# A transformer block on one core: setup rebuilt, token pairs on a partition, weights padded to 128 or 96 rows, images copied by ScalarE

### Which function is being tuned?

```python
# 1. GroupNorm of each image over 32 groups of 3 channels, then shifted-window attention
#    (8 x 8 windows, shift 4, 12 heads of 8), cosine scores, learned position bias:
table = sign(t) * log2(|t| + 1) / 3                      # 15 x 15 relative positions
bias  = 16 * sigmoid(relu(table @ cpb_w1.T + b1) @ cpb_w2.T)   # 225 positions x 12 heads
attn  = softmax(qn @ kn.T * scale + bias[relative position] + mask) ; x = x + attn @ v @ proj
# 2. LayerNorm over channels, then attention over bands of 16 tokens (6 heads of 16) ; x = x + gate * ...
# 3. LayerNorm, then a mixture of 4 experts (96 -> 384 -> 96, gelu), the top 2 weighted ; x = x + ...
```

### What does the change do?

Eight edits, all in how data is laid out and in the setup:

1. `token_pairs`: partition p of image b holds tokens 2p and 2p+1 (768 contiguous bytes in DRAM), where it held tokens p and 128+p (384 bytes each). The load of x, the store of the output, the permutation matrices and the places to which transposes write follow from it. The setup transposes write every other column of PSUM; the second attention's output transposes write columns 128 apart in turn; the copy to `xnT` of the second attention (L946) writes every other column.
2. The four attention weights are padded to 128 rows on the host, and the gate vector is a column of `w_proj1`; VectorE's fills of their last rows, and SP's wait for these, are gone. `w1` comes as 96 rows and 1 row, and carries the gating weights and `b2` as columns.
3. The shifted copies of the bias table are made by VectorE in one instruction over overlapping windows (`cpb_x`, 12 x 960), stored by one DMA from SP; the write of `cpb_t`, and the eight DRAM-to-DRAM copies, are gone. The eight loads of `bias_f` stay. A mirrored identity (`turned`) undoes the order of rows.
4. ACT copies the images from PSUM; VectorE takes the statistics from `xT_all`. The bank is free after ACT's copy alone.
5. The identity casts, `twice_ident`, the masks and the head scales are done between the statistics; of the variance's instructions one is merged.
6. The one-row fills of `moe_hi` and `moe_lo`, and those of `moe_xT`, are gone: `moe_xn` has a 97th column of ones, which is transposed with the rest, so that TensorE's transposes, ACT's copies and VectorE's subtraction of the expert inputs cover 97 rows.
7. SP loads `w_qkv0` and `w_proj0` ahead of the second attention's weights.
8. `experts_loaded` counts one load in place of three.

```diff
+def token_pairs(tokens):
+    return tokens.rearrange("b h w c -> (b h w) c").rearrange("(b p i) c -> p b (i c)", p=P, i=PER_IMAGE)
...
     def load_bias(eng, which):
-        eng.wait_ge(col_stored, 16 * WIN)
+        eng.wait_ge(col_stored, 16)
...
     def sync_program(sp):
         sp.dma_start(perm[:], a["permutations"]).then_inc(perm_loaded, 16)
...
-            sp.dma_start(x_all[:, part, :], xv[:, part, :]).then_inc(x_loaded[i], 16)
-        sp.wait_ge(weights_padded, 4)
-        sp.dma_start(s["w_qkv"][1][0:K1, :], a["w_qkv1"]).then_inc(w_qkv1_loaded, 16)
-        sp.dma_start(s["w_qkv"][0][0:K1, :], a["w_qkv0"]).then_inc(weights_loaded, 16)
-        sp.dma_start(s["w_proj"][0][0:K1, :], a["w_proj0"]).then_inc(weights_loaded, 16)
-        sp.dma_start(s["w_proj"][1][0:K1, :], a["w_proj1"]).then_inc(w_proj1_loaded, 16)
-        sp.dma_start(s["gate_vec"][:], a["gate_vec"]).then_inc(w_proj1_loaded, 16)
-        store_columns(sp, range(0, WIN // 2))
+            sp.dma_start(x_pairs[:, part, :], xv[:, part, :]).then_inc(x_loaded[i], 16)
+        sp.dma_start(s["w_qkv"][0][:], a["w_qkv0"]).then_inc(weights_loaded, 16)
+        sp.dma_start(s["w_proj"][0][:], a["w_proj0"]).then_inc(weights_loaded, 16)
+        sp.dma_start(s["w_qkv"][1][:], a["w_qkv1"]).then_inc(w_qkv1_loaded, 16)
+        sp.dma_start(s["w_proj_gate"][:], a["w_proj1"]).then_inc(w_proj1_loaded, 16)
+        sp.wait_ge(cpb_table, 1)
+        sp.dma_start(col_dram.ap(), cpb_x[:].rearrange("h i r c -> h i (r c)")).then_inc(col_stored, 16)
         load_bias(sp, range(WIN))
-        sp.dma_start(s["w1"][:], a["w1"]).then_inc(s["w1_loaded"], 16)
+        sp.dma_start(s["w1"][0:C, :], a["w1"][0:C]).then_inc(s["w1_loaded"], 16)
+        sp.dma_start(s["w1"][C:K1, :], a["w1"][C:K1]).then_inc(s["w1_loaded"], 16)
         sp.dma_start(s["w2"][:], a["w2"]).then_inc(s["w2_loaded"], 16)
-        sp.dma_start(s["w_gate"][:], a["w_gate"]).then_inc(s["experts_loaded"], 16)
-        sp.dma_start(s["b2_cols"][:], a["b2"]).then_inc(s["experts_loaded"], 16)
...
     def gpsimd_program(pool):
-        nc.gpsimd.memset(s["moe_hi"][C:K1, :, :].bitcast(F32), 1.0).then_inc(set_once, 1)
-        nc.gpsimd.memset(s["moe_lo"][C:K1, :, :].bitcast(F32), 0.0).then_inc(set_once, 1)
+        for k in range(2):
+            nc.gpsimd.memset(s["moe_xn"][k][:, :, C:K1], 1.0).then_inc(set_once, 1)
...
     def scalar_program(act):
-        act.wait_ge(cpb_table, 1)
-        act.dma_start(rel_dram.ap(), cpb_t[:]).then_inc(rel_stored, 16)
-        store_columns(act, range(WIN // 2, WIN))
-        act.wait_ge(scale_step, 1)
-        nc.scalar.activation(logit[:], logit[:], ACT.Exp).then_inc(scale_step, 1)
+        for b in range(B):
+            if b == 12:
+                act.wait_ge(scale_step, 1)
+                nc.scalar.activation(logit[:], logit[:], ACT.Exp).then_inc(scale_step, 1)
+            act.wait_ge(xT_ready, b + 1)
+            nc.scalar.activation(xT_all[:, b, :], bank[b % 2][0:C, 0:T], ACT.Copy).then_inc(xT_copied, 1)
...
     def tensor_program(pe):
             if b >= 2:
                 pe.wait_ge(xT_copied, b - 1)
-                pe.wait_ge(stats_ready, b - 1)
...
+            places = bank[b % 2][0:C, 0:T].rearrange("c (j i) -> c i j", i=PER_IMAGE)
+            for i in range(PER_IMAGE):
+                last = pe.transpose(places[:, i, :], x_all[:, 2 * b + i, :], perm[:, 1, :])
...
     def vector_program(v):
-        v.tensor_scalar(cpb_t[:], cpb_t[:], 16.0, None, ALU.mult).then_inc(cpb_table, 1)
-        for b in range(B):
-            v.wait_ge(xT_ready, b + 1)
-            nc.vector.tensor_copy(xT_all[:, b, :], bank[b % 2][0:C, 0:T]).then_inc(xT_copied, 1)
-            nc.vector.bn_stats(stats[:, b, :], bank[b % 2][0:C, 0:T]).then_inc(stats_ready, 1)
+        windows = bass.AP(tensor=whole.tensor, offset=whole.offset,
+                          ap=[list(whole.ap[0]), [1, WIN], [side, side], [1, WIN]])
+        v.tensor_scalar(cpb_x[:], windows, 16.0, None, ALU.mult).then_inc(cpb_table, 1)
+        def statistics(images):
+            for b in images:
+                v.wait_ge(xT_copied, b + 1)
+                nc.vector.bn_stats(stats[:, b, :], xT_all[:, b, :]).then_inc(stats_ready, 1)
+        ...  # ident_bf, ident_h, twice_ident
+        statistics(range(0, 4))
+        ...  # masks, logit (scale_step 1)
+        statistics(range(4, 14))
+        ...  # wait scale_step 2, head_scale, inv_scale2
+        statistics(range(14, B))
...
     # second attention: transposes of the output, copy of the input
-                pe.transpose(to[:, 0:P], o_tm[:, 0, :], ident)
-                last = pe.transpose(to[:, P:T], o_tm[:, 1, :], ident)
+                pairs_of = to.rearrange("c (i k j) -> c k j i", i=PER_IMAGE, k=PER_IMAGE)
+                pe.transpose(pairs_of[:, 0], o_tm[:, 0, :], ident)
+                last = pe.transpose(pairs_of[:, 1], o_tm[:, 1, :], ident)
-            v.tensor_copy(xnT[0:C, halo:].rearrange("c (i t) -> c i t", i=PER_IMAGE),
+            v.tensor_copy(xnT[0:C, halo:].rearrange("c (t i) -> c i t", i=PER_IMAGE),
...
     # experts
-    xn = [sb(f"moe_xn{k}", [P, CT, C]) for k in range(2)]
+    xn = s["moe_xn"]                                      # [P, CT, K1]
-            last = pe.transpose(x_bank[c][0:C, j * P:(j + 1) * P], xn[c % 2][:, j, :], ident)
+            last = pe.transpose(x_bank[c][0:K1, j * P:(j + 1) * P], xn[c % 2][:, j, :], ident)
-            last = vector.tensor_scalar(xn[c % 2][:, j, :], x_all[:, u, :], s["ln_mean"][:, u:u + 1],
+            last = vector.tensor_scalar(xn[c % 2][:, j, 0:C], x_all[:, u, :], s["ln_mean"][:, u:u + 1],
```

More of the change, by code:

```diff
@@ L89, in build @@
         moe_hi, moe_lo = (sb("moe_" + n, [K1, CHUNKS, CHUNK], F32R) for n in ("hi", "lo"))
+        moe_xn = [sb(f"moe_xn{k}", [P, CT, K1]) for k in range(2)]
         moe_xT = [sb(f"moe_xT{k}", [K1, CHUNK]) for k in range(2)]
@@ L258, in loads_and_tables @@
     side = 2 * WIN - 1
[L260 to L265, removed]
     def load_bias(eng, which):
[L269 to L270 removed]
+        eng.wait_ge(col_stored, 16)
+        cols = col_dram.ap().rearrange("h i x -> i h x")
@@ L371, in vector_program @@
     def vector_program(v):
-        for w in (*s["w_qkv"], *s["w_proj"]):
-            v.memset(w[C:P, :], 0.0).then_inc(weights_padded, 1)
         v.memset(ones97[:], 1.0)
-        for k in range(2):
-            v.memset(s["moe_xT"][k][C:K1, :], 1.0)
         for layer in range(2):
@@ L409, in vector_program @@
+        def statistics(images):
+            for b in images:
+                v.wait_ge(xT_copied, b + 1)
+                nc.vector.bn_stats(stats[:, b, :], xT_all[:, b, :]).then_inc(stats_ready, 1)
+        v.wait_ge(perm_loaded, 16)
         v.tensor_copy(s["ident_bf"][:], ident)
         v.tensor_copy(s["ident_h"][:], ident)
-        for part in range(2):
-            rows = slice(part * KEYS, (part + 1) * KEYS)
-            v.tensor_scalar(s["twice_ident"][rows, :].rearrange("p (w q) -> p w q", w=2),
-                            perm[rows, 0, None, rows].to_broadcast([KEYS, 2, KEYS]), QK_SCALE0 * QK_SCALE0, None,
-                            ALU.mult)
+        v.wait_ge(turned_loaded, 16)
@@ L1210, in experts @@
     x_bank = [bank[0], bank[2]] + [bank[0]] * (CHUNKS - 2)
-    out_v = out.rearrange("b h w c -> (b h w) c").rearrange("(u p) c -> p u c", p=P)
+    out_v = token_pairs(out)
     BATCHES = ((0, 2), (2, CHUNKS))
@@ L1657, with rows @@
     b0 = cat([b0[:C], np.zeros(C, np.float32), b0[2 * C:]])
+    def rows(parts, count=P):
+        parts = cat(parts)
+        return cat([parts, np.zeros((count - len(parts), parts.shape[1]), np.float32)])
+    gate = np.array(L1_attn_gate)[:, None]
     arrays = {
         "x": np.array(x),
-        "w_qkv0": cat([np.array(L0_conv_qkv_w).T, b0[None]]),
-        "w_proj0": cat([np.array(L0_conv_proj_w).T, np.array(L0_conv_proj_b)[None]]),
-        "w_qkv1": cat([np.array(L1_attn_qkv_w), np.array(L1_attn_qkv_b)[None]]),
-        "w_proj1": cat([np.array(L1_attn_proj_w), np.array(L1_attn_proj_b)[None]]),
-        "gate_vec": np.array(L1_attn_gate)[:, None],
+        "w_qkv0": rows([np.array(L0_conv_qkv_w).T, b0[None]]),
+        "w_proj0": rows([np.array(L0_conv_proj_w).T, np.array(L0_conv_proj_b)[None]]),
+        "w_qkv1": rows([np.array(L1_attn_qkv_w), np.array(L1_attn_qkv_b)[None]]),
+        "w_proj1": cat([rows([np.array(L1_attn_proj_w), np.array(L1_attn_proj_b)[None]]), rows([gate])], 1),
         "logit_scale": np.array(L0_conv_logit_scale).reshape(HEADS0),
```

137 lines of the change are left out of this document (71 added, 66 removed).

### What did one profiled run look like?

One profiled execution on the slowest core, in us unless ns is written; L12 is line 12 of the kernel. 1 busy time (PEld: TensorE's weight loads), 2 busy tenths in 40 slices (PEclk: granted clock), 3 DMA queues, 4 the chain that ended last, 5 costly groups with the idle time before them and its releaser, 6 DMA issues.

```text
span 478.4 us, 14646 instructions
## 1 busy us (share of the span) xinstructions
PE 416.1 (87%) x5290; PEld 312.2 (65%) x5290; DVE 347.8 (73%) x962; ACT 336.9 (70%) x900; POOL 132.2 (28%) x300
## 2 busy tenths in 40 slices
PE   2547799999999998789999999798998999999995
PEld 1114567666766666567777777576865677777773
DVE  5975688787878787666677667737759777778775
ACT  1006897878787877478888888846786677777773
POOL 8203223333333332234343334428602000000000
PEclk9999999999999999999999999959999999999999
DMA  7112000000000000000000000003100413303300
GB/s 176 23 25 72 24 3 1 0 0 0 0 0 0 0 1 2 1 3 3 1 0 0 0 0 1 2 1 97 38 1 18 127 27 82 83 2 82 82 16 16
DMA packets 13495, 12.12 MB, mean 25 GB/s; under 512 B 11971, under 2 KB 12327, under 8 KB 12696
## 3 DMA queue, kind: packets, MB, share of 16 engines
q1 hardware_dynamic: 12296, 11.55, 9.4%
q10 hardware_dynamic: 1072, 0.08, 0.2%
q0 software_dynamic: 96, 0.09, 0.1%
HBM read 10.07 MB, written 1.70 MB: 25 GB/s over the span
## 4 chain that ended last, share of the span: by engine, by line
PE 50%; ACT 18%; DVE 13%; DMA 7%; SPq 6%; issue 5%; POOL 0%; DVEq 0%; ACTq 0%; POOLq 0%
PE bank L664 6%; DMA w<-in_w 5%; PE score_banks L719 4%; PE score_banks L1282 4%; ACT qT L797 4%; PE score_banks L1279 4%; PE score_banks L1280 4%; ACT kT L798 3%; PE bank L709 3%; PE bank L652 3%; PE score_banks L1268 3%; PE score_banks L1269 3%; PE score_banks L1270 3%; ACT probsT L817 3%; DVE qk L905 2%
## 5 line engine op out<-in xcount | busy, mean ns | idle before, releaser
L1431 DVE TENSOR_TENSOR hidden_lo<-hidden,hidden_hi 128x512 fp32r<-128x512 f32 x96 | 65.6, 685 | 20.4 <-ACT hidden_hi L1335 20.3
L983 POOL TENSOR_TENSOR stack<-qk,ones 128x192 f16<-128x192 f32 x64 | 32.5, 507 | 166.2 <-DVE qk L905 99.1
L840 DVE TENSOR_REDUCE negmax<-score_banks 128x12 bf16<-128x768 f32 (+1 forms) x64 | 48.4, 757 | 24.5 <-PE score_banks L626 24.5
L1333 ACT ACTIVATE hidden<-score_banks 128x512 f32<-128x512 f32 x64 | 38.4, 600 | 24.2 <-PE score_banks L1270 18.3
L652 PEld LDWEIGHTS bank<-vals,probsT 128*64 128x64 f32 (+1 forms) x1536 | 35.5, 124 | 29.8 <-ACT probsT L814 18.5
L652 PE MATMUL bank<-vals,probsT 128*64 128x18 f32 (+1 forms) x1536 | 41.2, 206 | 15.1 <-DVE oT L877 5.6
L664 PE MATMUL bank<-w_qkv,xnT 128*128 128x192 f32 x128 | 39.0, 388 | 9.9 <-DVE qk L905 7.7
L719 PE MATMUL score_banks<-perm,probs 128*128 128x128 f32 x288 | 42.5, 275 | 0.6 <-ACT probs L787 0.6
L1282 PE MATMUL score_banks<-hidden_lo,w_hi 128*96 128x512 f32 x96 | 38.5, 401 | 2.5 <-DVE hidden_lo L1431 2.4
L1279 PE MATMUL score_banks<-hidden_hi,w_hi 128*96 128x512 f32 x96 | 38.7, 403 | 0.6 <-ACT hidden_hi L1335 0.6
L1335 ACT ACTIVATE hidden_hi<-score_banks 128x512 fp32r<-128x512 f32 x64 | 38.0, 593 | 0.0
(11 more groups left out here) (192 smaller groups left out, 1048.9 us busy)
## 6 DMA issues: line engine op xcount, KB each, us to landing
xT_all<-gate_scratch SPq DMA_DIRECT2D x8, 768.0 KB, 5.2
x_all<-in_x SPq DMA_DIRECT2D x4, 384.0 KB, 7.1
out<-moe_final SPq DMA_DIRECT2D x8, 192.0 KB, 2.2
w<-in_w SPq DMA_DIRECT2D x1, 582.0 KB
w<-in_w SPq DMA_DIRECT2D x1, 576.0 KB, 26.8
perm<-in_permutations SPq DMA_DIRECT2D x1, 320.0 KB, 3.3
w_qkv<-in_w_qkv SPq DMA_DIRECT2D x2, 109.1 KB
bias_f<-col_scratch SPq DMA_DIRECT2D x8, 24.0 KB
```

The source lines that it names most:

```text
L840: v.tensor_reduce(negmax[:].rearrange("p (g h) -> p g h", g=2), score_banks[k][:, :, 0:half].rearrange("p g (h j) -> p g h j", j=KEYS), AX ...
L1333: nc.scalar.activation(hidden[m % 2][:], h_bank[m % HBUF], ACT.Gelu)
L1431: v.tensor_tensor(hidden_lo[m % HBUF][:], hidden[m % 2][:], hidden_hi[m % HBUF][:], ALU.subtract).then_inc(q["hidden_lo"], 1)
```

### How long did it take before?

| | us |
|---|---|
| median of three runs | 480.76 |
| the profiled execution, its own time | 480.18 |
| its span, first to last instruction | 478.4 |
| TensorE matmuls busy | 416.1 |
| VectorE busy | 347.8 |
| ACT busy | 336.9 |
| GpSimd busy | 132.2 |

### Faster or slower?

Faster: a run takes 2.8% less time than it did.

Four runs of the changed kernel took 467.24 to 471.18 us, median 468.8; four of the kernel before, on the same chip, 479.65 to 485.49, median 481.32. The ratio is 0.972, 95% interval 0.9671 to 0.9769: 2.8% faster (the two medians alone give 0.974). Medians and ranges in this document are those of all runs of a kernel; the ratios leave out the few that were over 1.5% above its fastest. The profiled execution took 468.63, its span is 466.8 us and its mean granted clock 0.985. The prediction was 469.7, range 466.8 to 474.0.

What follows compares the result with a forecast made beforehand. VectorE's setup program was taken to bound the start of `xnT`, and all later steps to follow it. Gains of 10.4 (setup), 0.5 (`w1`) and 0.2 (output) sum to 11.1 us: 469.7 us forecast, range 466.8 to 474.0.

Steps and rivals of the forecast that it cites:

- What bounds setup: Setup up to the first `xnT` at 32.96: VectorE's program; what its end gains, the whole program gains unless a load is late.
- Table: VectorE's position table in setup: without GpSimd's fills, two instructions at 0.38, window copy 1.1; ready at 11.0, not 15.6.
- Image loop: Setup's transposes and copies: 1.22 us per pair of images in place of 1.57, TensorE waiting for ACT's copy.
- After the loop: From the last statistics to `xnT`: 3.2 us in place of 5.01, by moved work and one merged variance instruction.
- `xnT`: End of setup: `xnT` starts at 22.6, a gain of 10.4 us.
- `w1`: Expert weight load, 25.77 us: ACT's wait of 0.49 goes, 0.5 gained; the rest lay beside the attention, giving nothing.
- Bias table, fills of weights, output: Bias loads issued by 19.2, nothing lost; VectorE's weight fills, nothing; last output store gains 0.2, between nothing and 0.9.
- within 1 us of 445.4 less 0.7: Sign: distance from first `xnT` to the end stays near the old 445.4, less 0.7 for `w1` and output; otherwise wrong.
- The clock: Rival, chance 0.26: TensorE's faster level comes in setup's image loop; limited to 0.9 there, 1.6 in all, total 468.1.
- Strided writes: Rival, chance 0.06: TensorE's transposes writing single columns apart cost up to 9.9 us; 479.6 at most, 474.7 at half.
- other slowness: Rival, chance 0.06: setup's table is slow for its 12 rows or element count; ends at 22.0, total 479.7, no change.
- GpSimd's normalising: Rival, chance 0.04: in the experts, rows of 97 elements make it slower and the bound; 484.3 at double time.

Runs made afterwards that it cites:

- before_fills_later: Kernel before, with GpSimd's two one-row fills held until the bias table is ready: 485.1 us, 1.0051.
- rows_97: Changed kernel with the four attention weights as 97-row transfers after VectorE's tail fills, and `w1` as one transfer: 477.24 us, 0.9903.
- after_again: The changed kernel once more, unaltered: 469.67 us, 0.9759.
- images_first_pool: Changed kernel with images 0 to 3 ahead of the position table, and identity casts, twice_ident and mask copies on GpSimd: 469.26 us, 0.9744.
- x_held: Changed kernel with SP's four loads of x held until the position table's three small loads have landed: 467.57 us, 0.9702.
- busy_gaps: Changed kernel with idle matmuls, results never read, in TensorE's pauses after the image loop and in the attention's start: 472.58 us, 0.9787.

### Why was the prediction right, point by point?

*What bounds setup.* Right: what `xnT` gained stood at the end too, 12.01 there and 11.35 at `moe_final`, with the ups and downs told under the sum.

*Table.* Right in its cause, mis-sized in two terms that partly cancelled. The reciprocal was priced at 0.38 and takes 1.55, its own price: I took all three old durations for the fills' doing, though rows for the same shape spread from 1.55 to 2.89 and I took no price from the lowest. The window copy was priced at 1.1 and takes 0.65. Table from start to end 2.54, predicted 1.9; the slack that the prediction gave VectorE behind it took the rest.

*Image loop.* 1.22 us a pair predicted, 1.20 measured (ACT's rows start every 1.20). Wrong in mechanism: TensorE doesn't wait for ACT, it is itself the bound, 32 transposes without a gap in 9.48 us, 1.19 for four. The 1.22 was worked out from a TensorE that waits for a copy, so that it fits is luck. The prediction's own figures pointed at TensorE: four transposes were two times 0.63, more than the 1.22 allowed. *After the loop* 3.2 predicted; 17.72 to 20.95 is 3.23.

*`xnT`.* A gain of 10.4 predicted, 10.7 measured from load to `xnT`. I had not seen that setup's start is a random 4.6 to 8.4 us, and named only "up to 1 us" for it.

*`w1`.* "The rest of that load's 25.77 us lay beside the attention and gives nothing" is the step that failed, though not for the sum. It gives nothing only as long as setup ends at 33. A transfer that ends at a fixed time is a second path; with setup 4 us shorter and no padding it took back the gain (before_fills_later), and without padding the changed kernel loses 6.3 (rows_97). The 0.5 itself held: the gain rose by 0.6 where the wait had stood. The chain named both the setup and this DMA.

*Bias table, fills of weights, output.* Right: no wait at L338; store 0.25, 0.2 predicted. The eight loads were issued in 2.78 us, priced at 5.55, and by 15.07, so there was more room than the 19.2 of the prediction.

*The sum.* 11.1 predicted; 11.35 at `moe_final` and 0.25 for the store is 11.6. The mechanism carries it, 10.7 from load to `xnT`, 0.6 for `w1` and 0.25 for the store. That the profiled execution shows the same is luck, since an early landing (1.3), a late change of TensorE's level (1.6 lost) and 0.3 won later cancel. My bound "within 1 us of 445.4 less 0.7" fails narrowly in the first profile (466.8 - 20.95 = 445.85) and holds in the second (467.3 - 23.04 = 444.26). In the first the program reached the faster level one step later: after L665 at 34.47 still took 1.01, and the gain fell from 12.0 to 10.4 there. In after_again L665 took 0.59 at 36.56, an earlier step, and 1.6 us came back. That term is the clock's and not the change's.

*The rivals.* The clock did not rise within the loop of the changed kernel: transposes have 419 to 450 ns to the last. But the rival came true in two executions of its relatives. TensorE's timeline of rows_97, then of images_first_pool:

```profile
10.14 3.41 PE L358 MATMUL bank<-perm,x_all 128*96 128x128 f32 x12
13.75 0.76 PE L358 MATMUL bank<-perm,x_all 128*96 128x128 f32 x4 [0.20 <-ACT xT_all L331]
```
```profile
14.13 0.68 PE L373 MATMUL bank<-perm,x_all 128*96 128x128 f32 x4 [0.28 <-ACT xT_all L346]
```

There TensorE does wait for ACT, and two images take 0.95 to 0.96 us in place of 1.19. In rows_97 the last statistics end 12.08 us after the landing in place of 12.80, a gain of 0.7 where the prediction allowed 0.9; 0.25 of it are lost after the loop, where VectorE waits 0.62 for the slow load of `w_qkv0`. Nothing in that kernel's loop differs from the changed one's, so the same may happen in some of its executions; its two profiles don't show it. In x_held (after 9.2 us of transposes, L367 took 0.74) the level rose at the loop's end, in busy_gaps behind it among the idle matmuls, when little was left to gain by it. The Trainium skill (TensorE: Matmul & The Clock Gate, Part 1: The HAM clock gate) has sustained activity release the throttle; these four traces agree, while in the changed kernel 9.48 us of transposes without a gap did not show it. Strided writes cost nothing: L701 has a median of 314 ns, L699 had 315. The table has no other slowness than the reciprocal's. GpSimd's normalising has a median of 691 ns over 97-element rows, 689 before.

### What carries over to other kernels?

When a stretch is shortened, ask first which transfers end at a fixed time behind it: a change can measure as nothing by itself and be worth several us beside another, so test the two together before dropping one. Where an instruction's duration looks odd, compare its end with the ends of other engines' instructions: ends that coincide again and again point to a lock, and the neighbours with their own price stand out. And count a stage from the event that starts it, so that the scatter of its loads isn't taken for the change.

### What did the runs show of the hardware that I had not expected?

- Three DMAs of 1.5 to 6 KB, issued by 2.1 us, landed between 4.56 and 8.41 us; the same kernel gave 4.92 and 7.06. The two executions in which part or all of x was held back gave 4.56 and 5.25, but 4.92 and 4.94 came with none held back, so that is not shown to be the cause.
- A reciprocal of 12 x 225 fp32 elements takes 1.55 us, 6.9 ns for an element of the row, while a tensor_scalar takes 0.27 for 225 and 0.65 for 960.
- The granted clock reads 1.00 from the start while matmuls run at the pace of 1.2 GHz (L665 at 0.98 and 1.01), until the first change of level is recorded: the durations decide. The kernel x_held reads 0.50 in the same stretch with the same 0.98.
